# Image mixer in three stages, its LayerNorms as TensorE products, placed inside the sorter's block

## What was changed

The mixer becomes a class whose parts are issued from within the sorter. Its preparation stands in the sorter's first block, its rounds after the last merge of the sorting proper and before the merge with the list of self loops. A LayerNorm is now: a product with identity minus 1/128 (centred values), a copy and a square on ScalarE, eight products of the squares with a column of 1/128 (variance), square root and reciprocal, eight products that spread the reciprocals over the partitions, and one multiplication on VectorE. In round r the first stage has image r, the second r - 1, the third r - 2; the whole pass is written out, 66 rounds without a device loop. `ln1_ps` is one buffer instead of two. GpSimd has no part in the rounds. The sorter turns through two cells of 512 columns of PSUM in place of one array of 4096, in eight chunks instead of four. The argument `u` is a place at which a piece of the sort could be issued; here it does nothing.

```diff
-def mixer(nc, io, tables):
...
+class Mixer:
...
+        self.ROUNDS, self.GAPS = self.IMAGES + 2, 8
...
+        self.identb = sb("identb", [P, P], BF16); self.ident = sb("ident", [P, P]); self.cen = sb("cen", [P, P]); self.share = sb("share", [P, 1])
...
+        self.ln1_ps = ps("ln1_ps", [P, self.PIX]); self.conv_ps = ps("conv_ps", [P, self.PIX]); self.ln2_ps = ps("ln2_ps", [P, self.PIX])
...
+        go(v.tensor_scalar(self.cen[:, :], self.ident[:, :], 1.0 / C, None, ALU.subtract))
...
+    def vector(self, v, r, u):
+        S = self.S
+        k, j = r - 2, r - 1
+        if self.has(k):
+            v.wait_ge(S["conv2"], k + 1)
+            need(v, S["xm"], k)
+            v.scalar_tensor_tensor(out=self.z2[:, :], in0=self.conv_ps[:, :], scalar=self.scale[:, 1:2], in1=self.out1[:, :],
+                                   op0=ALU.mult, op1=ALU.add).then_inc(S["z2"], 1)
+        u()
+        if self.has(k):
+            v.wait_ge(S["z2"], k + 1)
+            v.scalar_tensor_tensor(out=self.sum2[:, :], in0=self.z2[:, :], scalar=self.last_shift, in1=self.xin[:, k % self.WIDE, :],
+                                   op0=ALU.add, op1=ALU.add).then_inc(S["sum2"], 1)
+            v.wait_ge(S["sum2"], k + 1)
+            v.wait_ge(S["neg2"], k + 1)
+            need(v, S["xc2"], k - 1)
+            need(v, S["stx%d" % (k % 2)], 16 * (k // 2))
+            v.scalar_tensor_tensor(out=self.xm[:, k % 2, :], in0=self.neg2[:, :], scalar=self.less2, in1=self.sum2[:, :],
+                                   op0=ALU.mult, op1=ALU.add).then_inc(S["xm"], 1)
+        u()
+        if self.has(j):
+            v.wait_ge(S["sd1"], j + 1)
+            need(v, S["bc1"], j)
+            v.reciprocal(self.rs1[:, :], self.sd1[:, :]).then_inc(S["r1"], 1)
+        u()
+        if self.has(j):
+            v.wait_ge(S["bc1"], j + 1)
+            v.wait_ge(S["sq1"], j + 1)
+            need(v, S["sg1"], j)
+            need(v, S["z1"], j)
+            v.tensor_tensor(self.xn[:, :], self.xc1[:, :], self.ln1_ps[:, :], ALU.mult).then_inc(S["xn"], 1)
+        if self.has(k):
+            v.wait_ge(S["sd2"], k + 1)
+            need(v, S["bc2"], k)
+            v.reciprocal(self.rs2[:, :], self.sd2[:, :]).then_inc(S["r2"], 1)
+        u()
+        if self.has(k):
+            v.wait_ge(S["bc2"], k + 1)
+            v.wait_ge(S["sq2"], k + 1)
+            need(v, S["rows"], k - 1)
+            need(v, S["stt%d" % (k % 2)], 16 * (k // 2))
+            v.tensor_tensor(self.tn[:, k % 2, :], self.xc2[:, :], self.ln2_ps[:, :], ALU.mult).then_inc(S["tn"], 1)
+        u()
+        u()
+        if self.has(j):
+            v.wait_ge(S["conv"], j + 1)
+            v.wait_ge(S["xn"], j + 1)
+            need(v, S["out1"], j)
+            v.scalar_tensor_tensor(out=self.z1[:, :], in0=self.conv_ps[:, :], scalar=self.scale[:, 0:1], in1=self.xn[:, :],
+                                   op0=ALU.mult, op1=ALU.add).then_inc(S["z1"], 1)
+        u()
+        if self.has(j):
+            v.wait_ge(S["z1"], j + 1)
+            v.wait_ge(S["neg1"], j + 1)
+            need(v, S["z2"], j)
+            need(v, S["sg2"], j)
+            v.scalar_tensor_tensor(out=self.out1[:, :], in0=self.neg1[:, :], scalar=self.less1, in1=self.z1[:, :],
+                                   op0=ALU.mult, op1=ALU.add).then_inc(S["out1"], 1)
+        u()
+
+    def centered(self, pe, out, x, signal):
+        for hf in range(self.HALVES):
+            last = pe.matmul(out[:, hf*512:(hf+1)*512], self.cen[:, :], x[:, hf*512:(hf+1)*512], start=True, stop=True)
+        last.then_inc(signal, 1)
+    def variance(self, pe, out, square, signal):
+        for b in range(self.BLK):
+            last = pe.matmul(out[:, b:b+1], square[:, b*P:(b+1)*P], self.share[:, :], start=True, stop=True)
+        last.then_inc(signal, 1)
+    def spread(self, pe, out, rs, signal):
+        for b in range(self.BLK):
+            last = pe.matmul(out[:, b*P:(b+1)*P], rs[:, b:b+1].broadcast_to([P, P]), self.ident[:, :], start=True, stop=True)
+        last.then_inc(signal, 1)
+    def convolve(self, pe, j, hf):
+        rows_of = self.H // self.HALVES
+        for t in range(self.TAPS):
+            dy, dx = t // 3, t % 3
+            last = pe.matmul(self.conv_ps[:, hf*512:(hf+1)*512], self.w1T[:, t, :],
+                             self.sg1[:, j % 2, hf*rows_of+dy:hf*rows_of+dy+rows_of, dx:dx+self.W],
+                             start=(t == 0), stop=(t == self.TAPS - 1))
+        return last
+    def tensor(self, pe, r, u):
+        S = self.S
+        k, j = r - 2, r - 1
+        u()
+        u()
+        if self.has(k):
+            pe.wait_ge(S["xm"], k + 1)
+            need(pe, S["rw"], k)
+            self.centered(pe, self.ln2_ps, self.xm[:, k % 2, :], S["xc2"])
+        u()
+        if self.has(j):
+            pe.wait_ge(S["r1"], j + 1)
+            self.spread(pe, self.ln1_ps, self.rs1, S["bc1"])
+        if self.has(k):
+            pe.wait_ge(S["sq2"], k + 1)
+            self.variance(pe, self.ln2_ps, self.sq2, S["var2"])
+        u()
+        if self.has(k):
+            pe.wait_ge(S["r2"], k + 1)
+            self.spread(pe, self.ln2_ps, self.rs2, S["bc2"])
+        u()
+        if self.has(j):
+            pe.wait_ge(S["sg1"], j + 1)
+            need(pe, S["z2"], j)
+            self.convolve(pe, j, 0)
+        u()
+        if self.has(j):
+            self.convolve(pe, j, 1).then_inc(S["conv"], 1)
+        if self.has(r):
+            pe.wait_ge(S["x%d" % (r % self.WIDE)], 16 * (r // self.WIDE + 1))
+            need(pe, S["xn"], r)
+            self.centered(pe, self.ln1_ps, self.xin[:, r % self.WIDE, :], S["xc1"])
+        if self.has(k):
+            pe.wait_ge(S["tn"], k + 1)
+            for b in range(self.BLK):
+                last = pe.matmul(self.ln2_ps[:, b*ROW:(b+1)*ROW], self.tn[:, k % 2, b*P:(b+1)*P], self.wg[:, :], start=True, stop=True)
+            last.then_inc(S["rows"], 1)
+        u()
+        u()
+        if self.has(j):
+            pe.wait_ge(S["sg2"], j + 1)
+            for hf in range(self.HALVES):
+                last = pe.matmul(self.conv_ps[:, hf*512:(hf+1)*512], self.w2T[:, :], self.sg2[:, hf*512:(hf+1)*512], start=True, stop=True)
+            last.then_inc(S["conv2"], 1)
+        if self.has(r):
+            pe.wait_ge(S["sq1"], r + 1)
+            self.variance(pe, self.ln1_ps, self.sq1, S["var1"])
+
+    def scalar(self, act, r, u):
+        S, BLK = self.S, self.BLK
+        k, j = r - 2, r - 1
+        if self.has(k):
+            act.wait_ge(S["z2"], k + 1)
+            need(act, S["xm"], k)
+            act.activation(self.neg2[:, :], self.z2[:, :], ACT.Relu, bias=self.relu_shift2, scale=-1.0).then_inc(S["neg2"], 1)
+        u()
+        u()
+        if self.has(k):
+            act.wait_ge(S["xc2"], k + 1)
+            need(act, S["tn"], k)
+            need(act, S["var2"], k)
+            act.activation(self.xc2[:, :], self.ln2_ps[:, :], ACT.Copy)
+            act.activation(self.sq2[:, :], self.ln2_ps[:, :], ACT.Square).then_inc(S["sq2"], 1)
+        u()
+        if self.has(k):
+            act.wait_ge(S["var2"], k + 1)
+            need(act, S["r2"], k)
+            act.activation(self.sd2[:, :], self.ln2_ps[:, 0:BLK], ACT.Sqrt, bias=self.eps[:, 1:2]).then_inc(S["sd2"], 1)
+        u()
+        if self.has(j):
+            act.wait_ge(S["xn"], j + 1)
+            need(act, S["conv"], j - 1)
+            act.activation(self.sg1[:, j % 2, 1:self.H+1, 1:self.W+1], self.xn[:, :].rearrange("p (h w) -> p h w", w=self.W),
+                           ACT.Sign, bias=self.col["b11"]).then_inc(S["sg1"], 1)
+        u()
+        u()
+        if self.has(r):
+            act.wait_ge(S["xc1"], r + 1)
+            need(act, S["xn"], r)
+            act.activation(self.xc1[:, :], self.ln1_ps[:, :], ACT.Copy)
+        if self.has(j):
+            act.wait_ge(S["z1"], j + 1)
+            need(act, S["out1"], j)
+            act.activation(self.neg1[:, :], self.z1[:, :], ACT.Relu, bias=self.relu_shift1, scale=-1.0).then_inc(S["neg1"], 1)
+        u()
+        if self.has(r):
+            need(act, S["var1"], r)
+            act.activation(self.sq1[:, :], self.ln1_ps[:, :], ACT.Square).then_inc(S["sq1"], 1)
+        if self.has(j):
+            act.wait_ge(S["out1"], j + 1)
+            need(act, S["conv2"], j)
+            act.activation(self.sg2[:, :], self.out1[:, :], ACT.Sign, bias=self.sign_shift2).then_inc(S["sg2"], 1)
+        u()
+        if self.has(k):
+            act.wait_ge(S["rows"], k + 1)
+            need(act, S["str%d" % (k % 2)], 16 * (k // 2))
+            table = self.ln2_ps[:, 0:BLK*ROW].rearrange("p (b r) -> p b r", r=ROW)
+            act.activation(self.tables["agg"][:, k*BLK:(k+1)*BLK, :], table[:, :, 0:16], ACT.Identity)
+            act.activation(self.rw[:, k % 2, :, :], table, ACT.Identity).then_inc(S["rw"], 1)
+        if self.has(r):
+            act.wait_ge(S["var1"], r + 1)
+            need(act, S["r1"], r)
```

(192 more changed lines are left out.)

635 lines of the change are left out of this document (245 added, 390 removed).

## The program it belongs to

```python
x = x + conv_block(ln_c(x))                     # ln_c: over the 128 channels, eps 1e-6
# conv_block, all convolutions with sign(w) * mean|w| :
#   out1 = bn1(conv3x3(sign(x + b11))) + x + b12;  out1 = where(out1 > 0, out1, a1 * out1) + b13
#   out2 = bn2(conv1x1(sign(out1 + b21))) + out1 + b22;  out2 = where(out2 > 0, out2, a2 * out2) + b23
t = to_tokens(x)                                # 64 x 1024 tokens of 128 channels
t = t + graph_ffn(ln_t(t))                      # ln_t: over the channels, eps 1e-5
# graph_ffn: h = x @ W_gat (128 x 16); attention over 524288 random edges and 32768 self loops,
#   softmax per target; layernorm; top 2 of 4 experts per token; experts 128 -> 256 -> 128 with GELU
x = from_tokens(t, x)
```

## Where the time went without the edit

| | |
|---|---|
| time, median of 3 runs | 8356.2 us (8355.94 to 8357.17) |
| the profiled execution | 8355.27 us, span 8353.5 us |
| busy in the span | PE 39%, DVE 46%, ACT 24%, POOL 58% |
| first z1 of the mixer starts, last z1 starts | 1361.7 us, 2217.5 us |
| busy from 1700 to 1800 us (mixer) | PE 85.95, PEld 60.99, DVE 86.44, ACT 78.76, POOL 56.55 us |
| granted clock there | 0.88 |
| busy from 800 to 1000 us (sorter) | DVE 188.51, PE 19.57, ACT 9.58 us; granted clock 0.56 |

### One profiled run, no edit

The page is one execution under the profiler, slowest core; times in us unless marked ns, Lnnn a source line. Parts: engine busy times, 40 slices in busy tenths (PEclk is TensorE's granted clock), DMA queues, the critical chain, the costliest instruction groups (busy, mean ns, idle before and its releaser), DMA issues. The chain is left out here.

```text
span 8353.5 us, 49926 instructions
## 1 busy us (share of the span) xinstructions
PE 3238.8 (39%) x10085; PEld 1502.2 (18%) x10147; DVE 3830.6 (46%) x7442; ACT 2005.6 (24%) x3788; POOL 4882.5 (58%) x4842
## 2 busy tenths in 40 slices
PE   0011005888644444434434344343443444410134
PEld 0011003566411111111111111111111111100001
DVE  9998996888653221222222222222122221221488
ACT  0000004777522222222222222222222222210011
POOL 0000002555477777777777777777777777777552
PEclk9955557888777777777777677776777777765555
DMA  0000002334311221211212112122121221111266
GB/s 20 0 0 0 1 21 64 120 120 126 97 44 38 52 52 38 51 43 46 51 38 51 49 40 51 38 51 51 38 52 38 51 51 38 48 34 17 78 205 219
DMA packets 333987, 464.52 MB, mean 56 GB/s; under 512 B 158255, under 2 KB 233986, under 8 KB 317058
## 3 DMA queue, kind: packets, MB, share of 16 engines
q1 hardware_dynamic: 186282, 406.11, 13.9%
q0 software_dynamic: 147552, 56.95, 6.2%
HBM read 232.79 MB, written 229.93 MB: 55 GB/s over the span
## 5 line engine op out<-in xcount | busy, mean ns | idle before, releaser
L868 POOL DMA_INDIRECT e_got<-rows,e_index x4352 | 4121.1, 947 | 1326.1 <-issue 1326.1
L938 DVE TENSOR_TENSOR e_adv<-e_got,e_near 128x256 f32<-128x256 f32 x68 | 53.7, 790 | 3148.4 <-DMA e_got<-rows,e_index 3148.3
L1397 ACT ACTIVATE ex_hh<-ex_hid_ps,ex_b 128x512 f32<-128x512 f32 x1024 | 696.9, 687 | 1826.9 <-PE ex_hid_ps L1317 1826.1
L1358 PE MATMUL ex_out_ps<-ex_turned,ex_b 36*128 36x512 bf16 x64 | 38.4, 601 | 2623.4 <-DVE ex_o L1410 2623.4
L1416 DVE TENSOR_TENSOR ex_hs<-ex_hh,ex_gate_ps 128x512 f32<-128x512 f32 x512 | 345.9, 686 | 716.8 <-ACT ex_hh L1397 713.1
L1368 PE MATMUL ex_kept_ps<-ex_hh,ex_w 128*128 128x512 f32 x1024 | 548.4, 617 | 273.2 <-ACT ex_kept L1389 273.2
L1363 PE MATMUL ex_out_ps<-ex_hs,ex_w 128*128 128x512 f32 x1024 | 638.3, 708 | 0.6 <-DVE ex_hs L1416 0.6
L710 POOL MEMSET q_word<- 128x128 int16 x1 | 0.2, 205 | 1075.4 <-POOLq L89 1075.4
L1317 PE MATMUL ex_hid_ps<-ex_tn,ex_w 128*128 128x512 f32 x1024 | 576.9, 648 | 0.0
L1317 PE MATMUL ex_hid_ps<-ex_lower,ex_w 128*128 128x512 f32 x1024 | 522.9, 592 | 0.0
L1358 PEld LDWEIGHTS ex_out_ps<-ex_turned,ex_b 36*128 36x128 bf16 x64 | 6.4, 101 | 2675.4 <-DVE ex_o L1410 2675.4
(11 more groups left out here) (381 smaller groups left out, 6371.6 us busy)
## 6 DMA issues: line engine op xcount, KB each, us to landing
e_got<-rows,e_index POOLq DMA_INDIRECT x4352
kept<-ex_kept SPq DMA_DIRECT2D x64, 1024.0 KB, 8.0
c_kept<-kept SPq DMA_DIRECT2D x64, 1024.0 KB, 5.6
sums<-e_out SPq DMA_DIRECT2D x68, 768.0 KB, 3.6
m_xin<-in_x_dram SPq DMA_DIRECT2D x64, 512.0 KB, 4.3
mid<-m_xm SPq DMA_DIRECT2D x64, 512.0 KB, 2.9
norm<-m_tn SPq DMA_DIRECT2D x64, 512.0 KB, 4.5
ex_tn<-norm SPq DMA_DIRECT2D x64, 256.0 KB, 4.7
```

Of the source, the lines that this page charges most:

```text
L868: pool.indirect_dma_start(got[:, at % 2, c, :], None, rows_d, bass.IndirectOffsetOnAxis(ap=index[:, at % 2, c:c+1], axis=0)).then_inc(S["g ...
L1397: act.activation(self.hh[:, s % 2, :], self.hid_ps[:, s % 2, :], ACT.Gelu, bias=self.b1[:, s % self.GATED // HID, s % HID:s % HID + 1]).th ...
```

## Expected

A ring of waits through three stages sets each mixer round at some 25.5 us: 64 rounds more by 11.9 us are +760 us, fill and preparation give back some 20, crossings cost about 10; 9105 us, range 8960 to 9250.

## Measured

The edit cost 10.7% of the run time.

| | before | after |
|---|---|---|
| time, median | 8356.14 us (8351.64 to 8358.23, 8 runs) | 9245.2 us (9242.45 to 9247.81, 8 runs) |
| ratio to before, 95% interval | | 1.1065 (1.1053 to 1.1077) |
| one round of the mixer, (last z1 - first z1) / 63 | 13.58 us | 28.21 us |
| busy per round: TensorE, VectorE | 11.7, 11.7 us | 21.3, 9.2 us |
| granted clock in the rounds | 0.88 | 0.79 |

The busy figures are those of a stretch of the mixer (1700 to 1800 us before, 1400 to 1800 us after), scaled to one round. The kernel is slower by 889 us.

The account below looks back on a forecast made before the run.

Parts of the forecast that it names:

- The direction: Whole kernel: slower by over 0.2%, chance 0.96; faster by over 0.2% had 0.03, within 0.2% 0.01.
- the ring: Mixer round: waits in program order through all three stages, from z2 to the next round's z2, 24.7 us.
- one for one: Mixer and what follows: GpSimd's gathers and the rest stay as they are, so the mixer's stage adds fully to the time.
- The round, 25.5 us forecast: Mixer: one round some 25.5 us against 13.6 before; 64 rounds more by 11.9 us are +760 us.
- 24.7 us: Mixer round: sum of the priced steps from z2 through the three stages to the 1x1 convolution, before hand-overs.
- hand-overs: Between the steps of a mixer round: they bring the sum of 24.7 us to some 25.5 us.
- The Relu of z2: ScalarE's list in the mixer round: comes after the next image's copy, the two priced at 2.3 us.
- The centring of xm: TensorE in the third stage: four instructions near 0.5 us each, 2.0 us on the ring.
- The convolution: TensorE's list in the mixer round: stands behind the spread and takes 4.8 us on the ring.
- Fill and preparation: Mixer: fewer rounds to fill and a preparation in the sorter's block give back some 20 us.
- The sorter's smaller cells: Sorter: turning in small cells at 0.36 us a square costs the sixteen crossings about 10 us.
- The rival that was named: Mixer round: products overlap, ScalarE's 10.5 us, with waits about 12.5, sets it; near 8270 us; no chance of its own given.

## Looking back

### Why the prediction was right, and where its sum was off

**The main cause.** The changed mixer works on three images at once, one per stage, in 66 rounds, and does its LayerNorms as TensorE products. It is slower because in each round one chain of waits runs through all three stages: each step starts when the one before it ends, and all of them add up to the round, 28.2 us on average. TensorE is busy 21.3 of 28.2 us, VectorE and ScalarE 9.2 and 9.1. The kernel before had a round of 13.6 us with TensorE and VectorE busy 11.7 us each. 64 images times 14.6 us are 936 us; what the mixer takes beside its 64 rounds, filling and preparation, fell by 84 us, which leaves the mixer's 852.6 of the 889 us. That waits and not the amount of work set the round is shown by three runs. With the token-table products done twice, 122 us more work for TensorE, the kernel took 9252.45 us instead of 9245.2. With seven of eight variance and spread products left out (the LayerNorms then cover one eighth of the pixels), TensorE had 15 us of work per round and the round was still 24.0 us (8965.82 us in all). And from there, moving the second LayerNorm one round later, with the same work, took the kernel to 8759.47 us. The LayerNorm products matter as links of the chain: centring, variance and spread of xm, centring of the next image and the Relu's wait for the next image's variance are some 11.6 us of the round (3.7 + 1.95 + 2.05 + 1.9 + 2.0).

The amount of work still puts a floor under what a better order could reach. With its clock mostly held up by added products, TensorE's own work was 17.9 us per round (23.2 us busy, 5.3 of them the added ones), above the whole round of 13.6 us before. As an estimate from these numbers, without any wait the changed mixer would still be 4.3 us per round, some 275 us, slower than the one before.

**The direction and the ring.** The prediction read from the program order that the third stage's LayerNorm stands ahead of the convolution in TensorE's list, and that the 1x1 convolution closes the ring. The timeline of the changed kernel has these hops in this order. It also said that the mixer adds to the time one for one, since GpSimd's gathers come behind it; the first gather moved by 890 us and the kernel by 889.

**The round, 25.5 us forecast, 28.2 measured.** This is the term that was mis-sized, 2.7 us times 64 or 173 us. The steps were added up to 24.7 us, and 0.8 were put on for hand-overs. One round of the common kind took 27.7 us (the 46 of this kind 27.5 on average), and its steps differ from the sum so:
- The Relu of z2 was taken as hidden beside sum2. It stands behind a square root in ScalarE's list that waits for TensorE's variances, and starts 2.0 us late. With the two exchanged it does start 2.0 us earlier, but the kernel gained 51 us and not 130: TensorE's clock then fell a second time in every round, not only in every third or fourth, and the spreads grew from 4.6 to 6.1 us.
- The centring of xm was priced at 2.0 us, near the 1.88 us that the same four instructions take at the upper clock level. It takes 3.7, at the lower level, behind an idle stretch of TensorE. The variances of the next image, which hold the Relu, take 3.4 us for the same reason.
- The convolution was priced at 4.81 us, a mixed-clock row of before. In such a round it runs at the upper level throughout, 4.13.

The other steps, their hand-overs included, come to what the 24.7 us had for them, so the 0.8 us put on top was not needed. The rest of the mean of 28.2 us comes from 17 of 63 rounds that take 30.0 us: in them the clock falls a second time, and the two spreads take 3.2 and 3.3 us instead of 1.95 and 2.05.

The lower clock was missing from the forecast as a cause of its own. With 23 wide products put into the two idle stretches of each round, the granted clock rose from 0.79 to 0.97 and the kernel took 9021.25 us, 224 us less with more work. That is a quarter of the whole loss: the 1.7 us of the centring, about 1.5 of the 2.0 us that the Relu waits, and 0.4 at the 1x1 product are this clock.

**Small terms.** Fill and preparation were put at 20 us given back; they are 84. The sorter's smaller cells were put at 10 us for the crossings. The sorter and the places take 37.7 us more, of which some 9 to 10 us are the mixer's preparation that now stands there. The rest, near 28 us, fits the crossings: VectorE does sixteen passes of 0.42 us on each instead of eight of 0.68 and waits longer for the turned cells; this was read from the traces, not tested alone. Errors of +173, -64 and +28 us leave the 140 us between 9105 and 9245, near the upper end of the range, 9250. That the time lies inside it is partly luck: had the mixer given back only the 20 us, it would have been 9309.

**The rival that was named.** That the products overlap and ScalarE sets the round, at 8270 us: ScalarE is busy 9.1 of 28.2 us, 32%, and the round is more than twice the 12.5 us of that case.

**What stays open.** With the second LayerNorm one round later the kernel took 9148.85 us, where the hops alone had been said to give 8860 to 8960. Its round fell by 1.85 us. Rounds with one fall of the clock took 24.5 us there against 27.5 in the changed kernel, and those with a second fall 27 against 30, so the order was worth 3 us; the second fall came in 46 of 63 rounds instead of 17, which took some 1.2 us back. The trace rows show what the falls cost, not why they became more frequent, and no run held the clock up in that order. Nor was the old LayerNorm (turning and statistics on VectorE) tried in the new three-stage order, so the parts of order and of products are known only from runs that leave products out.

### What to carry to other kernels

When a pipeline is folded into fewer stages, write down for one round what each engine's list waits for, in order, and look for a path that comes back to its start: its length is the round, however idle the engines are. A short operation in an in-order list behind a wait on another engine is as long as that wait. Before trusting a duration in such a sum, ask which clock level TensorE will have there: here TensorE, with two gaps of about 3 us in each round, did part of its work at half speed, and more than half of what moving the Relu won was paid back that way.

### What the runs showed of the hardware that was not expected

More work made the kernel faster: 5.3 us of products of 128x512 in the idle stretches of a round took 3.5 us off it. Products of 24 columns, 1.9 us more in one of the two stretches, did not (9252.45 against 9245.2 us); no trace of that run is read, and it filled only one stretch, so the two differ in more than the width. In the run with the Relu ahead of the square root, TensorE was busy 3.22 of 3.5 us with spreads and one-column variance products at a granted clock of 0.99, and in the 3.5 us behind that the clock was 0.51 though it was busy 3.19 of them. So the clock fell behind a stretch in which the profile shows TensorE busy nine tenths of the time. The same second fall came in 17 of 63 rounds of the changed kernel, and even with the wide products 14 of 63 rounds were 2.7 us longer than the rest. The Trainium skill, "TensorE: Matmul & The Clock Gate", section "HAM oscillation — how this bites in real kernels", describes re-throttling in loops whose TensorE waits in every turn; the changed kernel's trace agrees (3.4 us without a product, then 10 us at 0.50), while the second fall in the run with the Relu ahead came with no such gap: its longest just ahead of it was 0.6 us.
